# Key weights, key projection and key transposes moved ahead of the first half of the self-attention queries, and the fourth mask moved ahead of x

### Which function is being tuned?

```python
x = layernorm(x + self_attention(x))      # 32 query heads of 16, 8 key heads; rotary; causal
x = layernorm(x + cross_attention(x, ctx)) # 32 query heads of 128, 4 key heads; keys and values from ctx and x
x = layernorm(x + mixture(x))             # base matrix + 2 of 8 low-rank experts

# the self-attention
q, k, v = x @ Wq, x @ Wk, x @ Wv
q, k = rope(q), rope(k)
scores = q @ k.T / sqrt(16)               # causal mask
out = softmax(scores) @ v @ Wo
```

### What was edited?

The first key transfer is issued behind x instead of behind the first half of the query weights, and the transfers that wait for others wait for new ones. TensorE projects the keys first, transposes both key halves between the parts of the query projection, and writes all four masks ahead of x. VectorE rotates the keys ahead of the queries, ScalarE copies the keys ahead of them. The banks of the first transposes change, so the fourth mask no longer waits for the query copy, and the second half's projection waits for the first key copy.

```diff
--- before.py
+++ after.py
@@ -212,7 +212,7 @@
         block = ctx.enter_context(nc.Block())
 
 
-        QB, KEYB, VALB, QTB, KTB = bank[0:2], bank[6], bank[0], (bank[5], bank[1]), (bank[0], bank[6])
+        QB, KEYB, VALB, QTB, KTB = bank[0:2], bank[6], bank[0], (bank[0], bank[1]), (bank[1], bank[6])
         SC, WO_ACC = bank[2:6], bank[7]
         KB, VB, KXB, X1B = (bank[4], bank[0]), bank[1], bank[2], (bank[3], bank[5])
         XS, XPT, XO, XQT, XQ, XY = bank[0:2], bank[2:4], bank[4], bank[5], bank[6], bank[7]
@@ -289,15 +289,15 @@
                 sp.dma_start(wq[:, a, chunks, :], sa_wq[a, :, chunks, :]).then_inc(wq_in[2 * a + half], 16)
 
             sp.dma_start(xt[:], xt_in).then_inc(xt_landed, 16)
+            sp.dma_start(wkv[:, :, 0:KD], sa_wkv[:, :, 0:KD]).then_inc(wk_in, 16)
             query_weights(0, 0)
             query_weights(0, 1)
-            sp.dma_start(wkv[:, :, 0:KD], sa_wkv[:, :, 0:KD]).then_inc(wk_in, 16)
-
+
+            sp.wait_ge(wk_in, 16)
+            query_weights(1, 0)
             sp.wait_ge(wq_in[0], 16)
-            query_weights(1, 0)
+            query_weights(1, 1)
             sp.wait_ge(wq_in[1], 16)
-            query_weights(1, 1)
-            sp.wait_ge(wk_in, 16)
             sp.dma_start(wkv[:, :, KD:2 * KD], sa_wkv[:, :, KD:2 * KD]).then_inc(wv_in, 16)
             sp.dma_start(cx_raw[:], context).then_inc(cx_in, 16)
             for n in range(NW):
@@ -418,6 +418,8 @@
 
 
             def project_q(a, chunks):
+                if a == 1 and 0 in chunks:
+                    pe.wait_ge(kt_copied, 1)
                 for c in chunks:
                     if c % (C // 2) == 0:
                         pe.wait_ge(wq_in[2 * a + c // (C // 2)], 16)
@@ -436,7 +438,7 @@
             def project_v():
 
                 pe.wait_ge(wv_in, 16)
-                pe.wait_ge(kt_copied, 1)
+                pe.wait_ge(qt_copied, 1)
                 for c in range(C):
                     mm = pe.matmul(VALB[:, 0:KD], xt[:, c, :], wkv[:, c, KD:2 * KD], start=(c == 0), stop=(c == C - 1),
                                    skip_group_check=True)
@@ -463,9 +465,6 @@
                 for w in waves:
                     if w >= NS // 2:
                         pe.wait_ge(exp_done, w - NS // 2 + 1)
-                    elif w == NS // 2 - 1:
-
-                        pe.wait_ge(qt_copied, 1)
                     pe.matmul(SC[w % (NS // 2)][:], identb[:], maskb[:].unsqueeze(1).to_broadcast([P, GS, T]),
                               start=True, stop=False, skip_group_check=True)
 
@@ -668,17 +667,17 @@
 
             warm_up(WARM_START)
             pe.wait_ge(made, 5)
-            masked(range(NS // 2 - 1))
+            masked(range(NS // 2))
             add_x(range(C))
-            project_q(0, range(C))
             project_k()
+            project_q(0, (0, 1))
+            transpose_k(0)
+            project_q(0, (2, 3))
+            transpose_k(1)
+            project_q(1, (0,))
             transpose_q(0)
-            project_q(1, (0,))
-            masked((NS // 2 - 1,))
-            transpose_k(0)
             project_q(1, (1,))
             scores(0, range(NS // 2))
-            transpose_k(1)
             project_q(1, (2, 3))
             project_v()
             transpose_probs(0)
@@ -893,8 +892,8 @@
             act.dma_start(consts[:], table).then_inc(consts_in, 16)
             act.wait_ge(made, 13)
             bring_table(ACT.Exp)
+            keys_in_blocks()
             queries_scaled(0)
-            keys_in_blocks()
             exponentials(0)
             exponentials(1)
             probs_copy(0)
@@ -1157,10 +1156,10 @@
 
             dve.wait_ge(made, 6)
             dve.wait_ge(consts_in, 16)
-            rope_q(0)
             dve.wait_ge(k_ready, 1)
             rope_k(0)
             rope_k(1)
+            rope_q(0)
             negated_maximum(0)
             negated_maximum(1)
             rope_q(1)
```

### What does the profiler show before the change?

The page is one execution under the profiler, slowest core; times in us unless marked ns, Lnnn a source line. Parts: engine busy times, 40 slices in busy tenths (PEclk is TensorE's granted clock), DMA queues, the critical chain, the costliest instruction groups (busy, mean ns, idle before and its releaser), DMA issues.

```text
span 135.8 us, 2513 instructions; the slowest of 8 cores (134.1 to 135.8 us)
## 1 busy us (share of the span) xinstructions
PE 127.7 (94%) x846; PEld 103.7 (76%) x846; DVE 86.4 (64%) x211; ACT 95.8 (71%) x234; POOL 106.4 (78%) x109
## 2 busy tenths in 40 slices
PE   7959999999999999999999999999999999999940
PEld 1545866667888889898899899988999888876720
DVE  0034979576422467877867687788887987628752
ACT  3002997894898899999787986999986544506371
POOL 7000299999999999999999999999999999940000
PEclk9999999999999999999999999999999999999997
DMA  3855999998944834855653764664666000000002
GB/s 101 214 150 130 315 300 208 389 319 343 321 128 196 314 123 186 309 152 196 275 183 135 299 205 142 278 208 140 270 237 241 0 0 0 0 5 0 0 0 77
DMA packets 5682, 24.06 MB, mean 177 GB/s; under 512 B 675, under 2 KB 1955, under 8 KB 3366
## 3 DMA queue, kind: packets, MB, share of 16 engines
q1 hardware_dynamic: 5382, 23.75, 51.6%
q10 hardware_dynamic: 288, 0.15, 0.4%
HBM read 23.64 MB, written 0.26 MB: 176 GB/s over the span
## 4 chain that ended last, share of the span: by engine, by line
PE 88%; DMA 4%; DVE 4%; issue 1%; SPq 1%; ACT 0%; DVEq 0%; ACTq 0%
PE bank L402 58%; PE bank L393 13%; DMA wq<-in_wq 4%; PE bank L502 3%; PE bank L759 3%; PE bank L480 2%; PE bank L424 2%; PE bank L529 2%; PE bank L417 1%; PE bank L469 1%; PE bank L748 1%; DVE share_of L1048 1%; PE bank L752 1%; PE bank L441 1%; PE bank L765 1%
## 5 line engine op out<-in xcount | busy, mean ns | idle before, releaser
L363 POOL TENSOR_TENSOR wl<-raw,wh 128x512 fp32r<-128x512 f32 x72 | 90.3, 1293 | 0.5
L778 ACT ACTIVATE wh<-raw 128x512 fp32r<-128x512 f32 x66 | 36.5, 631 | 0.5 <-PE bank L402 0.5
L778 ACT ACTIVATE xpth<-bank 128x512 fp32r<-128x512 f32 x16 | 9.6, 601 | 11.4 <-PE bank L393 11.4
L402 PE MATMUL bank<-wh,xtl 128*128 128x512 f32 x40 | 17.0, 426 | 0.0
L402 PE MATMUL bank<-wh,xth 128*128 128x512 f32 x40 | 15.7, 393 | 0.0
L402 PE MATMUL bank<-wl,xth 128*128 128x512 f32 x40 | 15.7, 393 | 0.0
L1140 DVE TENSOR_SCALAR xp<-bank,xsum 128x256 f32<-128x256 f32 x32 | 14.0, 480 | 0.6
L866 ACT ACTIVATE bank<-bank,xmax 128x256 f32<-128x256 f32 x32 | 14.3, 450 | 0.0
L1131 DVE TENSOR_REDUCE xmax<-bank 128x2 f32<-128x512 f32 x16 | 11.0, 686 | 3.7 <-PE bank L402 3.7
L988 DVE TENSOR_TENSOR xptl<-bank,xpth 128x512 fp32r<-128x512 f32 x16 | 11.0, 687 | 3.2 <-ACT xpth L778 3.1
L402 PE MATMUL bank<-wl,xoh 128*128 128x512 f32 x32 | 12.9, 402 | 0.0
(11 more groups left out here) (162 smaller groups left out, 287.4 us busy)
## 6 DMA issues: line engine op xcount, KB each, us to landing
raw<-in_stream SPq DMA_DIRECT2D x17, 1024.0 KB, 6.2
raw<-in_stream SPq DMA_DIRECT2D x4, 512.0 KB, 11.2
wq<-in_wq SPq DMA_DIRECT2D x4, 256.0 KB, 4.0
wo<-in_wo SPq DMA_DIRECT2D x1, 1024.0 KB, 11.4
raw<-in_lora SPq DMA_DIRECT2D x1, 528.0 KB, 3.6
wkv<-in_wkv SPq DMA_DIRECT2D x2, 256.0 KB, 6.1
xt<-in_xt SPq DMA_DIRECT2D x1, 256.0 KB, 3.6
cx_raw<-in_context SPq DMA_DIRECT2D x1, 256.0 KB, 6.8
```

The costliest lines, as they stand in the source:

```text
L363: pool.tensor_tensor(piece(wl, n, j), piece(raw, n, j), piece(wh, n, j).bitcast(F32), ALU.subtract).then_inc(w_split, 1)
L402: mm = pe.matmul(o, l, r, start=(first and i == 0), stop=(last and i == len(ops) - 1), skip_group_check=True)
L778: return act.activation(o, i, ACT.Copy, scale=scale)
```

### How long did it take before?

| | before |
|---|---|
| time, median of 3 runs | 137.74 us (137.62 to 138.47) |
| span of the profiled execution, slowest core | 135.8 us |
| spans of all cores | 134.1 to 135.8 us |
| PE busy | 127.7 us (94%) |
| ACT busy | 95.8 us (71%) |
| POOL busy | 106.4 us (78%) |
| DVE busy | 86.4 us (64%) |
| chain that ended last | PE 88%, DMA 4%, DVE 4% |
| mean granted TensorE clock of the slowest core | 0.995 |

### Did it help?

The edit cost 0.68% of the run time.

| | before | after |
|---|---|---|
| median of 14 runs | 137.79 us | 138.59 us |
| range | 137.28 to 138.47 | 138.05 to 140.48 |
| span of the profiled execution, slowest core | 135.8 us | 136.3 us |
| spans of all cores | 134.1 to 135.8 | 135.4 to 136.3 |
| PE busy, slowest core | 127.7 us | 128.7 us |

The ratio is 1.0068 (95% interval 1.0047 to 1.0089): slower by 0.7%, where 0.3% faster was forecast. The forecast class (within 1%) holds; direction and range do not. Ratios and spans over several executions leave out those in which one half of the chip ran at a lower clock or the time lay over 1.5% above the kernel's fastest.

The account below looks back on a forecast made before the run. The prediction took the keys' copy to hold back the first scores, then the queries' after the change; scores 0.4 us earlier, with TensorE nearly never idle behind 31 us, gave 137.74 - 0.4 = 137.3 us, between 136.6 and 138.0.

Parts of the forecast that it names:

- forecast class: Whole kernel: time within 1% of before, chance 0.92; faster by over 1% 0.05, slower by over 1% 0.03.
- the keys' copy came last before: Before the self-attention's first scores: queries' copy done at about 11.2 us, keys' at about 12.3, so keys last by 1.1 us.
- the last early load would land at 8.0 to 8.5 us: Early loads: last query weights now land behind the key weights, estimated at 8.0 to 8.5 us.
- the keys would be projected while query weights still land: Start of self-attention: key projection, rotation and both copies fit into the wait for query weights, so the queries come last.
- the first queries would be projected 1.2 us after the last landing: First query projection: q_ready follows the last query weights' landing by 1.2 us, as before (7.67 to 8.86).
- the first scores would start at 11.9 us: First self-attention scores: 8.3 + 1.2 + 2.4 = 11.9 us, 0.4 us earlier than 12.32.
- The way named for the opposite outcome: Key weights land only at 7 us, first key transpose delays second query-projection half, q_ready 10.3, scores 0.4 us late: 138.2 us.
- the fourth mask gives nothing behind the scores: TensorE behind the first scores: removing the 0.4 us mask gives little; second queries' transpose at 16.07 waits for their rotation.
- taking a key transpose and a mask from behind the first scores gives little: Between first scores and second projection: little gain, as the second queries' transpose hangs on the scores' start, not TensorE's queue.
- a shift of the scores reaches the end: Behind 31 us TensorE has nearly no idle time, so a 0.4 us earlier start should reach the end as such.

### Why was the prediction wrong?

**The main cause.** In the changed kernel the key work stands ahead of the queries twice, in the queue of transfers and in TensorE's list, and TensorE had no idle time for it on most cores. Together this makes the first queries ready later than turning the rotations round gives back. In the median of the eight cores of the profiled execution the queries' rotation starts at 10.02 us instead of 8.36, 1.66 us later; from there to the first scores it takes 2.33 us instead of 3.33. The scores start 0.67 us later, the rest of the kernel moves along (18.4 us from the scores to the cross-attention in both), and the kernel takes 138.59 us instead of 137.79.

**First part: the transfers.** The key weights, sent ahead, move the landing of the first part of the query weights from 5.12 to 7.15 us in the median core, and that of the second part from 6.00 to 8.09. Changing only the order of the transfers in the old kernel gave a ratio of 1.0164 (1.0092 to 1.0236) and made the queries' rotation start at 9.74 us instead of 8.36, 1.38 us later. With 2 KB instead of 512 B rows in the key and value weights the rotation started at 8.78 us, and the span of the median core (from its first to its last instruction, a mean over the executions) was 0.66 us longer than before instead of 1.30.

**Second part: TensorE's list.** The key projection stands ahead of the query projection now, and the first key transpose stands between the query chunks and waits for the keys' rotation on VectorE. The chain of waits of five of the eight cores runs through that wait, on four of them with no transfer in it. The x blocks stand just ahead of the projections in TensorE's list. From the end of the x blocks to the queries' rotation it took 3.24 us on those four, and 1.87 us in the kernel before on the five cores with no transfer in their chain: 1.37 us more. Where the weights landed at the same time (7.45 and 7.46 us, both with 2 KB rows), the rotation started at 8.78 us with the old list and at 9.62 us with the new one.

**The two overlap.** By these figures each part alone is worth about 1.4 us on the start of the rotation (1.38 and 1.37), and together they make 1.66 us and not 2.8. They run side by side, so that what counts on a core is the later of the two rather than their sum. So a fix of one alone runs into the other. With both key transposes moved behind the whole first query half, and nothing else changed, the rotation started at 9.84 us; the span of the median core was 0.51 us longer than before, and that is no measurable gain on the changed kernel with only its fourth mask put back behind x (0.60 us, same session). With the 2 KB rows alone the rotation started at 9.62 us, and the span of the median core was 0.23 us longer than before. With both fixes the ratio was 0.9982 (0.9939 to 1.0024) and the loss in the median core was gone. The starts are each read from one profiled execution, and how the 0.8 us of the whole kernel divide between the two parts stays open.

**Step by step.**
- That the keys' copy came last before, 1.1 us behind the queries': right. The queries come last now, and what this gives back is 1.00 us in the median core.
- That the last early load would land at 8.0 to 8.5 us: right, 8.09.
- That the keys would be projected while query weights still land, in TensorE's wait and so at no cost, and that the first queries would be projected 1.2 us after the last landing, at 9.5 us, only some 0.6 us later than before: this step failed, in three terms. The wait was read on the slowest core, where the second part of the query weights landed at 7.67 us and TensorE waited for it. On the seven others it did not wait for that part; in the median core it landed at 6.00, and the rotation started at 8.36. The key projection and the transpose were put at nothing, and they made the way from the x blocks to the rotation 1.37 us longer on cores that waited for no transfer. And the first part of the query weights, which also lands behind the key weights (7.15 us instead of 5.12), was left out; on two cores of the changed kernel the chain of waits begins with it. A core that is late by its transfers loses little by a new order of transfers: the slowest core of before went from 12.32 to 12.09 us with its first scores, while the median core went from 11.69 to 12.36.
- That the first scores would start at 11.9 us and so 0.4 us earlier: the 11.9 was too early, as they start at 12.36 in the median core, and it was set against 12.32, the start on the slowest core. Against the median core's 11.69 the forecast itself is no gain.
- The way named for the opposite outcome (the key transpose in TensorE's list holds back the second half of the query projection, the scores 0.4 us late, 138.2 us) is half of what came about (137.74 + 0.4 is 138.1, a slip of 0.1 us). Its condition was wrong: the key weights did not land at 7 us but at 5.58. The list was full without that, from the masks, the x blocks, the key projection and the wait for the keys' rotation, and the price was put on the transpose alone and not on the projection ahead of it.
- That the fourth mask gives nothing behind the scores: not refuted. Its price ahead of x was not in the forecast; one mask more there, in the old kernel, gave 0.9978 (0.9950 to 1.0007).
- That taking a key transpose and a mask from behind the first scores gives little: right, 18.43 to 18.39 us from the scores to the cross-attention.
- That a shift of the scores reaches the end: right, with the other sign (0.67 us in the median core's scores, 0.8 us in the whole time).

### What carries over to other kernels?

Where a program runs on eight cores, read the baseline of a wait on several cores before costing a change of order: the slowest core of one execution may be the one on which the moved transfer was already late. A wait is free room for moved work only on the cores that have it. When work is moved ahead, follow it on both paths, the queue of transfers and the in-order list of the engine that uses both, and take the later of the two and not their sum; mending one path pays only down to the other. Weights that are sliced into short rows should be laid out so that a transfer reads long ones, above all those at the head of the queue; here that took about half of the order's cost away.

### What did the runs show of the hardware?

Key weights of 256 KB landed later behind x in 512 B rows than in 2 KB rows. Sent right behind x in short rows, they landed 1.6 to 1.8 us after x (medians of the cores, 3.94 to 5.58 in the changed kernel, 3.94 to 5.73 with the transfers alone), and in 2 KB rows 0.7 to 0.8 us (4.19 to 4.92 and 3.79 to 4.62). In the other runs it was up to 2.0 us with the short rows and 0.9 us with the long ones. The issue took 0.62 us instead of 0.42, here on core 1, first with the short and then with the long rows (ns):

```profile
L292 SPq DMA_DIRECT2D wkv<-in_wkv x1: 622/622/622, 1.2 to 1.2; - x1
```

```profile
L292 SPq DMA_DIRECT2D wkv<-in_wkv x1: 418/418/418, 1.2 to 1.2; - x1
```

The Trainium skill (DMA: Bandwidth & Descriptors, Specifications) puts the least transfer for line rate at 512 B. By that rows of 512 B should just be long enough; the 1.6 to 1.8 us against 0.7 to 0.8 say otherwise for these loads, whose short rows were also not contiguous in HBM, and the measurement decides.

The x blocks run mostly at one of two paces, depending on core and execution: weight loads of 333 ns or of 192 ns, with the matmuls 0.21 or 0.11 us apart, although the granted clock is shown as 1.00 in these stretches. TensorE had been busy with warm-up and masks since 0.78 us. What sets the change from one pace to the other is not shown. One mask more ahead of x cost nothing measurable (0.9978, 0.9950 to 1.0007).

Behind a wait of 2.0 us for weights the granted clock of one core fell to 0.50 from 9.2 to 12.0 us, when TensorE had been busy again since 8.2 us; another core of the same execution waited 1.8 us and kept 1.00. The Trainium skill (TensorE: Matmul & The Clock Gate, Part 1) has an idle TensorE at 1.2 and a busy one at 2.4 GHz. The two levels agree with this trace (0.50 and 1.00 of 2.4 GHz), but the fall came only between 8.8 and 9.2 us, after the wait had ended.
